# A chunk's finish on VectorE stands one turn behind its front, in place of two, in both relational stages

## The edit

`skewed` builds VectorE's order of the parts of the chunks in both relational stages (they share the function). Its argument `lag` goes from 2 to 1: turn k ends with finish(k-1) in place of finish(k-2). The other engines' orders, the tiles and the semaphores stay. At the end of a stage two finishes are left after the last middle, in place of three.

```diff
@@ -2477,7 +2477,7 @@
                             free(dve, ny_out, c, 16)
                             dve.tensor_tensor(ny[c.k][:, :, :].rearrange("p t d -> p (t d)"), o_ps[:, :],
                                               nx[c.k][:, :], ALU.add).then_inc(ny_ready[c.k], 1)
-                    skewed(dve, st, CH, front, middle, back, finish, lag=2)
+                    skewed(dve, st, CH, front, middle, back, finish, lag=1)
                     st.link(dve.tensor_copy(tail[:, :], s[0][:, T - 1, :]))
                     if first:
                         ready(dve, counted, at(CH // 2 - 1, 1))
```

## What the kernel has to compute

```python
def rgcn_conv(x, edge_index, edge_type, W, root, bias):
    n, d = x.shape
    src, dst = (edge_index[0], edge_index[1])
    seg = dst * R + edge_type
    msg = x[src]
    agg = jax.ops.segment_sum(msg, seg, num_segments=n * R).reshape(n, R, d)
    cnt = jax.ops.segment_sum(jnp.ones((src.shape[0],), x.dtype), seg, num_segments=n * R).reshape(n, R, 1)
    mean = agg / jnp.maximum(cnt, 1.0)
    return jnp.einsum('nrd,rdo->no', mean, W) + x @ root + bias

h = rgcn_conv(x, edge_index, edge_type, w1, root1, b1)
h = jax.nn.relu(batch_norm(h, gamma1, beta1))
out = rgcn_conv(h, edge_index, edge_type, w2, root2, b2)
```

## Where the time went without the edit

| | us |
|---|---|
| median of 3 runs | 5964.02 (5959.38 to 5967.57) |
| the profiled execution, its own time | 5964.16 |
| its span in the trace | 5962.5 |
| VectorE busy in the span | 4538.0 (76%) |
| TensorE matmul busy in the span | 3576.0 (60%) |
| stretch 3290 to 4115 (first relational stage): VectorE, TensorE busy | 669.11, 733.27 |
| stretch 4200 to 4862 (second relational stage): VectorE, TensorE busy | 476.14, 612.41 |

### Its profile

The page is one execution under the profiler, slowest core; times in us unless marked ns, Lnnn a source line. Parts: engine busy times, 40 slices in busy tenths (PEclk is TensorE's granted clock), DMA queues, the critical chain, the costliest instruction groups (busy, mean ns, idle before and its releaser), DMA issues. The chain is left out here.

```text
span 5962.5 us, 83046 instructions
## 1 busy us (share of the span) xinstructions
PE 3576.0 (60%) x20253; PEld 2893.9 (49%) x20253; DVE 4538.0 (76%) x9881; ACT 2129.5 (36%) x5553; POOL 3189.2 (53%) x3170
## 2 busy tenths in 40 slices
PE   6505554543222199996454888885999964444442
PEld 3202222322222199996111777674899963444442
DVE  9868886886788677787775788885676758888886
ACT  0003333443222144442565344443333324444443
POOL 7514446775777555551001444442565537777776
PEclk9856665555555589897565799897777876666655
DMA  2116653333666554441343556653999954443442
GB/s 55 41 38 188 188 175 90 100 103 89 86 98 98 80 96 93 88 93 39 113 139 116 96 111 110 111 111 66 187 208 205 207 154 112 111 108 108 108 108 66
DMA packets 519843, 669.14 MB, mean 112 GB/s; under 512 B 236610, under 2 KB 255521, under 8 KB 519758
## 3 DMA queue, kind: packets, MB, share of 16 engines
q1 hardware_dynamic: 414070, 567.45, 29.0%
q0 software_dynamic: 100992, 99.78, 20.7%
q10 hardware_dynamic: 4696, 1.07, 0.1%
HBM read 375.19 MB, written 296.99 MB: 113 GB/s over the span
## 5 line engine op out<-in xcount | busy, mean ns | idle before, releaser
L810 POOL DMA_INDIRECT ra_g<-x,last_i x392 | 376.2, 960 | 418.8 <-DVEq L2421 308.5
L810 POOL DMA_INDIRECT rb_g<-sum2a,last_i x392 | 399.7, 1020 | 280.4 <-DVEq L2421 153.0
L810 POOL DMA_INDIRECT a_g<-h,last_i x392 | 386.4, 986 | 287.2 <-DVEq L1816 176.7
L1857 PE MATMUL rb_m_ps<-wrel,rb_by_rel 128*128 128x64 f32 x3136 | 456.4, 320 | 42.6 <-DVEq L2441 42.6
L1857 PEld LDWEIGHTS rb_m_ps<-wrel,rb_by_rel 128*128 128x128 f32 x3136 | 452.1, 235 | 47.3 <-DVEq L2441 47.3
L821 POOL DMA_INDIRECT out<-a_y,out_i x392 | 402.2, 1026 | 135.9 <-issue 118.5
L810 POOL DMA_INDIRECT ca_g<-x_info,src_i x392 | 388.5, 991 | 159.7 <-issue 119.3
L810 POOL DMA_INDIRECT cb_g<-sum0a,last_i x392 | 401.4, 1024 | 131.8 <-issue 128.8
L810 POOL DMA_INDIRECT a_g<-sum2b,last_i x392 | 395.5, 1009 | 119.5 <-issue 119.5
L1857 PE MATMUL a_m_ps<-wrel,a_by_rel 128*128 128x64 f32 x3136 | 398.9, 293 | 0.0
L1857 PEld LDWEIGHTS a_m_ps<-wrel,a_by_rel 128*128 128x128 f32 x3136 | 393.4, 209 | 0.0
(11 more groups left out here) (625 smaller groups left out, 10511.2 us busy)
## 6 DMA issues: line engine op xcount, KB each, us to landing
x_info<-nf_x SPq DMA_DIRECT2D x48, 528.0 KB, 2.7
z_nodes<-nf_z SPq DMA_DIRECT2D x49, 512.0 KB, 3.1
rb_nz<-z_nodes SPq DMA_DIRECT2D x49, 512.0 KB, 10.4
nf_x<-in_x SPq DMA_DIRECT2D x48, 512.0 KB, 4.6
rb_nx<-in_x SPq DMA_DIRECT2D x48, 512.0 KB, 6.7
out<-rb_ny SPq DMA_DIRECT2D x48, 512.0 KB, 5.3
state<-a_s SPq DMA_DIRECT2D x49, 264.0 KB, 3.7
sum0a<-ca_s SPq DMA_DIRECT2D x49, 256.0 KB, 2.5
```

Source lines behind the costliest of these rows:

```text
L810: return pool.indirect_dma_start(out=tile, out_offset=None, in_=dram_t, in_offset=bass.IndirectOffsetOnAxis(ap=idx, axis=0))
L1857: last = nc.tensor.matmul(m_ps[:, t * D:(t + 1) * D], by_rel[:, rr, t * P:(t + 1) * P], wrel[:, which, rr, :], start=(rr == 0), stop=(rr = ...
```

## Expected

VectorE was taken to set the pace of both relational stages. 264 us (second stage's series) + 140 us (TensorE's slower pace) + 265 us (first stage) = 669 us, so 6633 us, range 6520 to 6840.

## On the chip

The edit cost 15.2% of the run time.

| | before | after |
|---|---|---|
| median, us | 5961.7 (5954.85 to 5967.57) | 6868.27 (6867.68 to 6871.05) |
| ratio, 95% interval | 1 | 1.1522 (1.1502 to 1.1542) |
| first relational stage, us | 876.7 | 1145.5 |
| second relational stage, us | 747.6 | 1386.2 |
| rest of the span, us | 4338.2 | 4337.6 |

A forecast was written before the change was run, and what follows sets the result against it.

The forecast's parts named there:

- That the finish, asked for one turn sooner, would have to wait in both stages: Both relational stages: finish(k-1) asks for other engines' results one turn sooner, when they are not there; 669 us in all.
- took up the slack: Strongest opposing case, both stages: other engines' slack absorbs the waits, only the shorter drain shows; about 5958 us, same 0.02, faster 0.01.
- VectorE, TensorE and VectorE in series in the second stage: Second stage: ny waits for root products behind the same turn's relation products; 5.5 us more a turn, 264 us over 48.
- TensorE's slower pace after its idleness: Second stage: idling longer each turn, TensorE runs matmuls at 191 ns against 113 ns; 94 to 240 us, taken as 140.
- The first stage: First relational stage: finish(k-1) waits for m, which ScalarE writes late in results(k-1); 5.5 us a turn, 265 us in 48.
- the clock term: Second stage: the 140 us forecast for TensorE's matmuls running slower after longer idleness in every turn.

## Looking back

### Why the prediction was right in its direction and too small

The main cause: after the change VectorE's last sum of a chunk (ny) in the second stage waits for root products that TensorE has only behind the 64 relation products of the same turn, and TensorE, idle through much of VectorE's share of the turn, ran these products and all that stands behind them in the turn at its lower clock. This wait took 655.5 us in 46 turns, and the second stage lost 639 us of the 907. With TensorE's root products moved ahead of the relation products, and nothing else undone, the second stage was back at 737.9 us (747.6 before the change). The other 269 us came from the first stage, where the finish waits in the same way for what ScalarE writes in the same turn; there the cause is shown for a part of the turns.

- **That the finish, asked for one turn sooner, would have to wait in both stages: right.** Nothing took up the slack; the rest of the kernel changed by less than 1 us.
- **VectorE, TensorE and VectorE in series in the second stage, forecast at 264 us (5.5 us a turn at full clock): right.** With TensorE's gaps filled by products that nobody reads, ny started 9.7 us after VectorE's parting in the turns with fast bursts, where the forecast had 9.6 us. These turns took 18.9 us, where a turn took 13.6 us before (48 of them, from 4204.0 to 4858.4): 5.3 us, 254 us in 48 turns. The Trainium skill (PSUM — Partial Sum Buffer, Engine vs sequencer instructions) says that matmuls start and complete in program order; the trace agrees: the root products never started ahead of the 64 products, though their own operands had long been there.
- **TensorE's slower pace after its idleness, forecast at 140 us (94 to 240): this is the step that failed.** What the second stage lost besides the series is 639 - 254 = 385 us, 8 us a turn. I took the pace of 25 matmuls after a pause, 191 ns each, for the slow pace, and let it hold for a part of the 64 products alone; the upper bound of 240 us has all 64 at that pace, but nothing behind them. That row had been cut off by the end of its window: the whole burst, shown below, took 13.10 us, 205 ns a product. In the kernel before 17 of this stage's 49 bursts took 11.6 us or more, and VectorE's wait for what stood behind them was 5.7 us in all. After the change the burst ran slowly as a whole: 217 ns each (13.92 us for 64, where 113 ns and 7.26 us are the fast pace), and the row products and root products behind them as well (1.06 us where 0.60, and 3.39 us where 1.95). From the first product to the end of the root products it was 18.0 us, where it had been 9.5 us. With TensorE kept busy all the time, the granted clock went from 0.56 to 1.00, the burst back to 7.26 us and the whole to 6522 us from 6868 us. The Trainium skill (TensorE: Matmul & The Clock Gate, HAM oscillation — how this bites in real kernels) describes loops whose bursts of matmuls, with waits between them, start at the lower clock each time; the trace agrees in that every burst of the second stage began at the lower clock (217 ns a product), and it kept that clock to its end.
- **The first stage, forecast at 265 us (5.5 us a turn): right in size, 269 us, but one of its two waits was left out.** The forecast was that ScalarE writes m, the weighted products that the finish sums, late in the turn. The profile puts the wait after the change down to TensorE's column sums instead (302.6 us in 47 turns), which I hadn't named. They hang on the same place in ScalarE's order, and m ended 0.05 us behind them in most turns, so either would have given this size: that it came out right is in part luck. With ScalarE's squares for the column sums moved out of the way, the stage gave back 33 us, 0.7 us a turn, and in 26 turns the sums waited for m in their place, 5.2 us in the mean. With m written ahead of the node roots as well, VectorE's wait for m went to 3.3 us and the turns with a fast burst to 19.6 us from 22.6 us. So m's place holds the finish in those turns; for the stage as a whole it isn't shown, as every second burst was slow and the stage stayed at 1146.7 us.

The burst that the forecast's row of 25 matmuls was cut from, in the kernel before:

```profile
4525.50 13.10 PE L1857 MATMUL rb_m_ps<-wrel,rb_by_rel 128*128 128x64 f32 x64 [1.91 <-DVEq L2441]
```

The range's upper end, 6840 us, was 28 us too low; the clock term was 245 us too small. Sized by the rows of one turn (18.0 - 9.5 = 8.5 us in place of the 2.9 that I took, 408 us in 48 turns) the same sum gives 264 + 408 + 265 = 937 us, 30 us above the measured 907; the slow bursts that the kernel before had of its own, with a granted clock of 0.79 in this stage, may be why, which no run shows.

Left open: what the first stage would take with ScalarE's m ahead and every burst at full clock. With 5 products of zeros in TensorE's gap one burst in three still ran slowly (the stage took 1085.7 us), and with 11 TensorE was itself the limit (1174.7 us). Nor was m moved ahead by itself, with the squares left in their place.

### What to carry to other kernels

The distance between two parts of a pipelined loop on one engine is set by where the other engines have their part in their own order: before you shorten it, look up for each wait of the moved part whether what it waits for stands ahead of or behind the same turn's work over there. Where it stands behind, moving it over there can give the whole loss back. And where a change makes TensorE wait inside every turn, price all of its work in the turn at the lower clock, not the first few matmuls: the second term can be larger than the wait that you set out to count. Before you take a pace from a row, see that its window didn't cut it off.

### What the runs showed of the hardware

- In the second stage after the change, 18 us of back-to-back work on TensorE, nearly all of it fp32, ran from end to end at the lower clock, turn after turn, after 4.5 and 3.0 us of idleness around 8 transposes: 217 ns for a 128x64 product against 113 ns. In the turn shown the granted clock was 1.00 from 5109.3 to 5112.2 us, while TensorE idled, and 0.50 from 5118.6 to 5136.0 us, while it worked.
- With 0.9 and 1.6 us of idleness left in each turn by products added in the gaps, the pace alternated, one turn of 18.9 us with a burst of 7.4 us and one of 25.4 us with a burst of 12.6 us; with none left the granted clock was 1.00 throughout.
- In the first stage after the change TensorE idled 7.0 us ahead of the column sums in a turn, and 48 of the 49 bursts took 7.26 us all the same. With 0.62 us of ScalarE's work moved, 21 of the 49 took 13.76 us; ahead of each of these TensorE's gap (5.05 us in one turn) stood before the transposes and no longer before the column sums. That the gap's place is the reason is not shown by a run of its own.
